# Node stage of a graph layer: another order of the work within a turn, and the rows normalised on GpSimd

### What is the reference?

```python
S = agg[:, :2*F] @ (W1_s / np.sqrt(2*F))
V = jnp.einsum('nmi,mc->nci', agg[:, 2*F:8*F].reshape(n, 2*F, 3), W1_v) / np.sqrt(2*F)
S = shifted_softplus(S)
S = S @ (W2_s / np.sqrt(C))
...
x = x + gnn(xn) + mix(xn)
xf = _layernorm(x, axis=-1)
logits = xf @ gate_w + router_gamma
rw, sel = jax.lax.top_k(softmax(logits), 2)
out = combine-weighted experts(xf); x = x + out
```

### What was edited?

On TensorE, `transpose_x1(t - 1)` goes ahead of the transposes of the sums, and `first_mixing(t + 1)` to the end of the turn. On ScalarE the softplus of tile t opens turn t, and the inverse root of tile t closes it (before: the inverse root of t - 1 early, the softplus of t + 1 at the end). On VectorE the addition is split, and `activate(t)` stands between its two parts (before: `activate(t + 1)` after both). The normalisation of the rows moves from VectorE to GpSimd, by groups of tiles ahead of their dispatches; the last group is tiles 8 and 9.

```diff
@@ GpSimd
+            def normal2(t):
+                pool.wait_ge(rstd2_ready, t + 1)
+                step(g.tensor_scalar(XF[0:NT, t, 0:D], X[0:NT, t, :], aggr[0:NT, t, 0:1], rstd[0:NT, t:t + 1],
+                                     ALU.subtract, ALU.mult))
             def dispatch(t):
-                pool.wait_ge(xf_ready, t + 1)
...
-            for t in range(NB):
-                dispatch(t)
+            turns = [range(t0, t0 + n) for t0, n in batches[:-2]] + [range(batches[-2][0], NB)]
+            for ts in turns:
+                for t in ts:
+                    normal2(t)
+                for t in ts:
+                    dispatch(t)
@@ ScalarE
-            ssp_part(0)
             for t in range(NB + 1):
+                if t < NB:
+                    ssp_part(t)
+                if t >= 1:
+                    copy_xT(t - 1)
                 if t + 2 < NB:
                     evac_sums(t + 2)
-                if t >= 1:
-                    inverse_std(t - 1)
-                    copy_xT(t - 1)
-                if t + 1 < NB:
-                    ssp_part(t + 1)
+                if t < NB:
+                    inverse_std(t)
@@ VectorE
-            def add_gnn(t):
+            def add_vectors(t):
                 xi = X[0:NT, t, C:D].rearrange("p (c i) -> p c i", i=3)
-                dve.wait_ge(sv_psum, t + 1)
+                dve.wait_ge(s_abs, 2 * t + 1)
                 v.tensor_tensor(xi, xi, PS[...], ALU.add)
+            def add_scalars(t):
                 dve.wait_ge(g_psum, t + 1)
                 ...
-            def normal2(t):
+            def read_logits(t):
                 dve.wait_ge(rstd2_ready, t + 1)
-                v.tensor_scalar(XF[0:NT, t, 0:D], X[0:NT, t, :], ...).then_inc(xf_ready, 1)
...
-            activate(0)
             for t in range(NODE_STEPS):
                 if t < NB:
-                    add_gnn(t)
-                if t + 1 < NB:
-                    activate(t + 1)
+                    add_vectors(t)
+                if t < NB:
+                    activate(t)
+                    add_scalars(t)
                 if 1 <= t < NB + 1:
-                    normal2(t - 1)
                     read_logits(t - 1)
@@ TensorE
             for t in range(NODE_STEPS):
+                if 1 <= t < NB + 1:
+                    transpose_x1(t - 1)
                 if t + 2 < NB:
                     transpose_sums(t + 2)
-                if t + 1 < NB:
-                    first_mixing(t + 1)
-                if 1 <= t < NB + 1:
-                    transpose_x1(t - 1)
                 if t < NB:
                     second_mixing(t)
                 if 1 <= t < NB + 1:
                     router_logits(t - 1)
+                if t + 1 < NB:
+                    first_mixing(t + 1)
```

More of the change, by code:

```diff
@@ L590, in gps_layer @@
         rstd2_ready = sem("rstd2_ready")
-        xf_ready, xfT_psum = sem("xf_ready"), sem("xfT_psum")
+        xfT_psum = sem("xfT_psum")
         xT_copied = sem("xT_copied")
@@ L1876, in add_gnn @@
                 v.tensor_scalar(var_eps[0:NT, t:t + 1], aggr[0:NT, t, 1:2], EPS, None, ALU.add).then_inc(var2_ready, 1)
-            def normal2(t):
+            def read_logits(t):
                 dve.wait_ge(rstd2_ready, t + 1)
-                v.tensor_scalar(XF[0:NT, t, 0:D], X[0:NT, t, :], aggr[0:NT, t, 0:1], rstd[0:NT, t:t + 1], ALU.subtract,
-                                ALU.mult).then_inc(xf_ready, 1)
-            def read_logits(t):
                 dve.wait_ge(logit_psum, t + 1)
```

### What did one profiled run look like?

The page is one execution under the profiler, slowest core; times in us unless marked ns, Lnnn a source line. Parts: engine busy times, 40 slices in busy tenths (PEclk is TensorE's granted clock), DMA queues, the critical chain, the costliest instruction groups (busy, mean ns, idle before and its releaser), DMA issues.

```text
span 1271.9 us, 16288 instructions
## 1 busy us (share of the span) xinstructions
PE 1186.9 (93%) x4134; PEld 702.7 (55%) x4134; DVE 1072.9 (84%) x1998; ACT 810.2 (64%) x1812; POOL 870.8 (68%) x795
## 2 busy tenths in 40 slices
PE   4999999989999999899999999999999999877995
PEld 3676666767776664344444444444444444866882
DVE  6958999999998995699999999999999997589335
ACT  3667777767777660576767767767677674664330
POOL 6357777777777775688888888888788881053650
PEclk8989999999999999999999999999999999977996
DMA  9247876887899966998898888988888871554557
GB/s 277 59 153 293 301 265 250 319 304 261 293 326 352 307 228 229 348 314 298 312 311 305 311 308 304 317 303 309 317 302 310 306 265 39 202 194 138 183 171 235
DMA packets 106608, 337.67 MB, mean 265 GB/s; under 512 B 16782, under 2 KB 17802, under 8 KB 100372
## 3 DMA queue, kind: packets, MB, share of 16 engines
q0 software_dynamic: 57264, 188.75, 41.3%
q1 hardware_dynamic: 49252, 147.88, 35.2%
HBM read 211.27 MB, written 125.30 MB: 265 GB/s over the span
## 4 chain that ended last, share of the span: by engine, by line
PE 71%; DVE 12%; DMA 7%; issue 4%; ACT 3%; POOL 2%; SPq 0%; DVEq 0%; POOLq 0%; ACTq 0%
PE PS L2340 21%; PE PS L2345 20%; PE PS L2272 10%; PE PS L2461 6%; DVE RR L1588 4%; PE PS L2124 3%; DMA edge_records<-RR 2%; PE PS L2102 2%; PE PS L2134 2%; DMA RR<-node_table,RR 2%; POOL edge_records L956 1%; DVE h_low L1581 1%; PE PS L2439 1%; PE PS L2270 1%; PE PS L2232 1%
## 5 line engine op out<-in xcount | busy, mean ns | idle before, releaser
L993 POOL DMA_INDIRECT RR<-node_table,RR x322 | 446.0, 1385 | 112.0 <-issue 64.1
L1253 ACT ACTIVATE RR<-RR 128x256 f32<-128x256 f32 x966 | 394.5, 494 | 194.3 <-PE PS L2345 156.5
L956 POOL DMA_INDIRECT edge_records<-RR x316 | 315.8, 999 | 108.3 <-issue 71.7
L2340 PE MATMUL PS<-RR 128*125 128x512 f32 x644 | 290.7, 594 | 5.8 <-DVE RR L1779 5.8
L2345 PE MATMUL PS<-RR 128*125 128x512 f32 x644 | 290.6, 594 | 0.0
L2340 PEld LDWEIGHTS PS<-RR 128*125 128x125 f32 x644 | 120.3, 188 | 163.1 <-issue 146.4
L2345 PEld LDWEIGHTS PS<-RR 128*125 128x125 f32 x644 | 121.4, 189 | 156.6 <-issue 156.6
L1588 DVE TENSOR_TENSOR RR<-PS,RR 128x512 f32<-128x512 f32 x237 | 160.5, 685 | 23.5 <-PE PS L2272 22.9
L2272 PE MATMUL PS<-wf_high,h_high 128*128 128x512 f32 x316 | 148.6, 470 | 12.5 <-DVE RR L1588 12.1
L1779 DVE TENSOR_TENSOR RR<-RR 128x1536 f32<-128x1536 f32 (+1 forms) x81 | 140.9, 1739 | 0.0
L2272 PE MATMUL PS<-wf_high,h_low 128*128 128x512 f32 x316 | 126.3, 400 | 0.0
(11 more groups left out here) (355 smaller groups left out, 1789.8 us busy)
## 6 DMA issues: line engine op xcount, KB each, us to landing
RR<-edge_records SPq DMA_DIRECT2D x48, 1040.0 KB, 6.6
expert_inputs<-RR SPq DMA_DIRECT2D x8, 2313.0 KB, 16.4
RR<-edge_records SPq DMA_DIRECT2D x27, 520.0 KB, 4.9
RR<-edge_records SPq DMA_DIRECT2D x15, 780.0 KB, 5.5
RR<-in_L_ffn_beta_w SPq DMA_DIRECT2D x8, 1024.0 KB
expert_w_raw<-in_L_ffn_expert_w SPq DMA_DIRECT2D x8, 1024.0 KB, 7.1
RR<-edge_records SPq DMA_DIRECT2D x31, 260.0 KB, 5.0
edge_records<-RR POOLq DMA_INDIRECT x322, 3.8
```

The lines of the kernel that those rows point to most:

```text
L956: g.indirect_dma_start(out=rec_dram, out_offset=place, in_=ST[:, j, :], in_offset=None).then_inc(scattered[c], 16)
L993: g.indirect_dma_start(out=GB[q % GBS][:, t, 1:5, :].rearrange("p k n -> p (k n)"), out_offset=None, in_=tab_dram, in_offset=bass.Indirect ...
L1253: last = a.activation(message_slot(q)[:, t, k:k + 5:4, :], GB[q % GBS][:, t, 0:k + 3:k + 2, :], ACT.Copy, scale=record_slot(q)[:, t, 4 * C ...
L2340: te.matmul(PS[0:NT, 2 * (r % PSS), :], OH[q % OHS][:, t, 0:NT], GB[q % GBS][:, t, 1:5, :].rearrange("p k n -> p (k n)"), start=(n == 0), ...
```

### What were the times without the change?

| what | value |
|---|---|
| time, median of 3 (lowest to highest) | 1275.28 us (1273.06 to 1276.45) |
| the profiled execution: its time, its span | 1273.96 us, 1271.9 us |
| busy share of the span: PE, DVE, ACT, POOL | 93%, 84%, 64%, 68% |
| node stage, from the first L2359 to the first L2439 | 1081.77 to 1153.96 us |
| a turn in the chain of waits, from one L2359 to the next | 5.11 us |
| idle of PE in such a turn, ahead of L2395 (waits for ACT L1310) | 0.76 us |
| L2381 of a turn, start to end | 0.39 us |
| choice of three tiles (L1900 to L1918), two tiles | 3.2 us, 2.8 us |
| places of three tiles (L1933 to L1926) | 0.87 us |
| issues of dispatch in the last batches, from one start to the next | 1.27 us |
| the last eight of them, start of first to end of last | 1138.98 to 1148.94 us |
| from the last issue's end to the first L2439 | 5.0 us |
| mean granted PE clock, 1092 to 1125 and 1125 to 1152 us | 1.00, 0.58 |

### Faster or slower?

Change in run time: +1.0%.

The changed kernel takes 1286.43 us (median of four runs, 1286.12 to 1290.9) against 1275.09 us before, now also the median of four runs: 11.3 us more. The ratio on record, over the runs of both kernels, is 1.0105 with a 95% interval of 1.0086 to 1.0123, so the change is slower by 0.9 to 1.2%; the quotient of the two medians, 1.0089, lies inside that interval.

What follows compares the result with a forecast made beforehand. Only the node stage (72 us) was to change, bounded by the loop through one tile and, at its end, by GpSimd. Terms 3.4 + 2.5 + about 0.5, some 6 us more, gave 1281.5 us, range 1276 to 1287.

Steps and rivals of the forecast that it cites:

- A loop through one tile leaves a plain turn no faster: Node stage: softplus of tile t + 1 waits for tile t's inverse root; about 5.0 us round, a plain turn gains 0.1.
- The choice of experts stands ahead of the next activate: Node stage: activate(t + 1) and the vector addition wait behind 3.2 us of choose; 1.6 us lost in each of two turns.
- 0.75 us where places waits for TensorE's last work of the turn: Node stage, order's part: VectorE's places waits for TensorE's last work of the turn, a loss of 0.75 us.
- The variance of tile 9: Node stage, VectorE: tile 9's variance was to come about 3.4 us later, the first term of the sum.
- the 0.5 us forecast between it and the places of tiles 6 and 7: End of the node stage: about 0.5 us more for places(2), which stands behind the logits.
- 1.5 us each, 3 us: GpSimd's end: normalising tiles 8 and 9 between dispatches costs 1.5 us each, 3 us, less 0.5 us of idle: 2.5.
- VectorE's shorter tail doesn't help, as GpSimd is behind: End of the node stage: VectorE's shorter tail gains nothing, as GpSimd, with eight issues of 1.27 us after places, sets the end.

### Why the prediction had the direction and missed the size

The kernel became slower by 11.3 us (1286.43 against 1275.09) where 6 were forecast. The main cause has two nearly independent halves, both in the node stage. With the new order alone the kernel took 1282.26 us and the stage 9.2 us longer: TensorE runs out of work while VectorE chooses the experts, and what it does next, at a lower clock, now stands in front of VectorE's next step. With the normalisation on GpSimd alone the kernel took 1282.04 us and the stage 6.6 us longer: normalising stands among GpSimd's last dispatches. With both the stage took 16.3 us longer, where the forecast's sum was 6.4.

The rest of the kernel gave some of that back: the edge stage ended 1.4 us earlier, and what follows the stage took 2.0 us less, of which the first expert product is 1.1; the remainder wasn't traced. No step of the forecast has this, so it is luck that the time still lies inside the stated range, 1276 to 1287. When both kernels ran again on one chip, the changed one took 1289.06 us, 14.4 us more than the 1274.67 us of the kernel before.

**A loop through one tile leaves a plain turn no faster: right.** In the new order a tile's softplus, second mixing, variance and inverse root follow each other, and only then the next tile's softplus starts. The forecast for a turn of this loop was 5.0 us; it took 4.95, against 5.11 before. TensorE's idle time ahead of the router's logits went, and a wait of 0.55 us for activate (VectorE's last step of the softplus) came in its place.

**The choice of experts stands ahead of the next activate: right in the length, wrong in the loss.** A turn with the choice of three tiles was put at 6.6 us (5.0 and a loss of 1.6); it took 6.52 (tiles 3 to 4). But it had taken 6.53 us before, and there the next turn made up for it with 4.14 us. So the loss came in the next turn.

**"0.75 us where places waits for TensorE's last work of the turn": the step that failed in the order's half.** Places, VectorE's working out of where the rows go, stands in the turn behind a choice. The forecast has no term for a lower clock there. But the choice leaves TensorE idle first, 2.05 us in one turn and 3.31 in the other, and behind that the granted clock was 0.53 and 0.52: router and first mixing took 1.69, 1.20 and 2.77 us in place of 0.94, 0.69 and 1.48, VectorE waited 3.80 us for them, and the turn took 7.93 us in place of the 5.75 forecast (5.0 and 0.75). With TensorE given products of no use during the choice the same turns took 5.21 and 5.22 us, so 2.7 us of each is the clock. With fewer such products, which didn't lengthen the turns ahead, and tiles 6 and 7 normalised earlier, they took 5.22 and 5.45. In the kernel before they took 4.14 and 4.84 us, the second at the lower clock too (granted clock 0.50 from 1126 to 1128 us): there places didn't have to wait for TensorE. So it is the order that makes the clock count. The two turns hold 6.9 of the 8.9 us by which the places of tiles 6 and 7 came later. The variance of tile 9, forecast 3.4 us later, came 8.8 us later; the 0.5 us forecast between it and the places of tiles 6 and 7 was 0.1.

The Trainium skill's page "TensorE: Matmul & The Clock Gate", section "What's actually happening", says that the throttled state is the default and that activity releases it. The traces agree where one stretch can be compared: 0.53 behind the wait of 2.05 us, and 1.00 there when products of no use filled the wait. But the length of a single wait doesn't decide it. The changed kernel kept 1.00 behind a wait of 1.42 us early in the stage, and the kernel before fell to 0.50 with no wait of TensorE above 0.76 us in the five turns ahead; what made it fall there stays open.

**"1.5 us each, 3 us": the step that failed in GpSimd's half.** The forecast put a normalisation of 512 elements a partition at 1.5 us, below the 1.87 us of its own row of that length, without a reason. One took 2.1 us on GpSimd (0.54 on VectorE), so the pair between the dispatches was 4.3 us and not 3. The pair of tiles 6 and 7 was left out of the sum; in the changed kernel it held the first dispatch back by 1.9 us past the end of its wait. One later issue took 1.88 us in place of 0.96. Together 7.1 us in place of 2.5. When tiles 6 and 7 were normalised earlier, into GpSimd's idle time, 1.5 us of that went: the first dispatch then waited for VectorE's places instead.

The Trainium skill's page "GPSIMD Engine Reference", section "Engine selection", puts an elementwise operation with two inputs at about half VectorE's speed and one with one input nearly at line rate. This one has one tensor input, and took 3.9 times as long (2.1 against 0.54 us); the measurement decides.

**"VectorE's shorter tail doesn't help, as GpSimd is behind": right.** With the old order and GpSimd normalising, the places of tiles 6 and 7 came 0.9 us earlier, but their rows then waited 2.5 us for GpSimd.

**Left out: VectorE's choice was slower beside GpSimd's work.** During the second choice GpSimd normalised tiles 3 to 5, and turn 6-7 took 7.94 us where turn 3-4, with the same choice, took 6.52. With the normalisation back on VectorE in the same order, and its 0.54 us in the turn, it took 6.95. GpSimd's being busy is not enough for it: with the old order GpSimd normalised all through the same choice, and turn 6-7 took 6.22 us (6.68 before).

With both repairs, TensorE busy during the choices and tiles 6 and 7 normalised earlier, the kernel took 1283.99 us against 1289.06 on the same chip, and the stage was 5.2 us shorter. That is still 9.3 us more than before: the loop through one tile can't hide a choice, and GpSimd still normalises two tiles between its last dispatches, for 4.4 us.

### What carries over to other kernels?

An order that runs one tile ahead can look like slack without a purpose. Before giving it up, list which engine's long occasional work (here a choice of 3.2 us) it was hiding. Where the new order makes TensorE idle, price the work that follows with the lengths that it has at the lower clock, if the kernel's own trace shows that clock anywhere, and not with those of a busy turn. Before moving work to an engine that is idle on average, put it into that engine's own program order: here GpSimd's dispatches took 19.4 of the stage's 72 us, but the moved work stood between the last of them, which set the end. When two runs of a kernel differ by more than the effect, mark off the stage in the traces at events that both have, and compare its parts.

### What did the runs show of the hardware that was not expected?

Three things. First, the clock: behind one wait of 2.05 us the granted clock was 0.53 for 5.7 us, though TensorE was busy for 5.67 of those. Behind the same wait it was 0.70 over that stretch in the kernel with tiles 6 and 7 normalised earlier, which is the same up to there, so the price of such a wait is not a fixed one.

Second, rows of VectorE that were slower beside GpSimd's work. The forms of the second choice on VectorE in the changed kernel while GpSimd normalised (mean ns after the busy time), and under them two of the same lines of the kernel with the order alone, where GpSimd did not:

```profile
L1917 DVE TENSOR_TENSOR RR<-RR 125x8 f32<-125x8 f32 x3 | 0.9, 294 | 0.1
L1909 DVE TENSOR_TENSOR RR<-RR 125x192 f32<-125x192 f32 x1 | 0.8, 762 | 0.0
L1898 DVE SCALAR_TENSOR_TENSOR RR<-small 125x8 f32<-125x8 f32 x1 | 0.7, 673 | 0.0
...
L1910 DVE TENSOR_TENSOR RR<-RR,small 125x192 f32<-125x192 f32 x1 | 0.4, 359 | 0.0
```

```profile
L1912 DVE TENSOR_TENSOR RR<-RR 125x8 f32<-125x8 f32 x3 | 0.5, 166 | 0.1
...
L1904 DVE TENSOR_TENSOR RR<-RR 125x192 f32<-125x192 f32 x1 | 0.4, 352 | 0.0
```

One comparison took 762 ns in place of 352, the three small additions 294 each in the mean in place of 166, and the last step of the logits (L1898) 673 ns in place of some 230 in the other kernel, while another operation of the comparison's shape kept its 359. The three delays together are 1.2 us, most of the 1.4 us by which this turn was longer than the one with the first choice. The same three delays stand in the second choice of all five traces that have both halves of the change. With GpSimd normalising in the old order, none of these lines was delayed there. The Trainium skill's page "Advanced Engine Details and Errata", section "Mode Summary", says that VectorE's second SBUF port is shared with GpSimd, and that GpSimd's instructions and those of VectorE that use both ports block each other. A delay beside GpSimd's work agrees with that; whether the delayed rows are of that kind, and what decides which are hit, was not tested.

Third, the other way round: one dispatch behind GpSimd's last normalisations was slow in all six traces with the normalisation on GpSimd, 1.47 to 2.19 us in place of 0.96. In each it started while VectorE ran one long comparison for its slot tables (128x1368, 1.58 us), and ended 0.85 to 0.95 us after that comparison's end. In the kernel before and in that with the order alone the dispatch had started just before the comparison, and took 0.96 us. This looks as if the issue waits for the comparison; no run moved the one against the other to show it.
